# Constant multiplications on TensorE in its pauses, and a store moved ahead of a load, in a two-layer network on 8 cores

**Profile.** The page is one execution under the profiler, slowest core; times in us unless marked ns, Lnnn a source line. Parts: engine busy times, 40 slices in busy tenths (PEclk is TensorE's granted clock), DMA queues, the critical chain, the costliest instruction groups (busy, mean ns, idle before and its releaser), DMA issues. The chain is left out here.

```text
span 326.7 us, 4918 instructions; the slowest of 8 cores (322.0 to 326.7 us)
## 1 busy us (share of the span) xinstructions
PE 279.9 (86%) x1802; PEld 222.8 (68%) x1802; DVE 140.5 (43%) x374; ACT 129.6 (40%) x346; POOL 3.4 (1%) x14
## 2 busy tenths in 40 slices
PE   0699999999979573999999999999930897999994
PEld 0565677677657562999998997999920675756683
DVE  1315456544654588112541173224233278880231
ACT  1344765566556744322222212012020677622230
POOL 0000000000000000000000000000002000000000
PEclk9999999999999777799999999999995599999999
DMA  6999996000000040168669778636954714000000
GB/s 168 296 289 300 341 342 209 0 2 1 2 0 3 0 144 25 64 202 262 203 221 297 272 246 289 204 110 206 322 199 167 289 39 95 0 2 2 0 0 16
DMA packets 13649, 47.61 MB, mean 146 GB/s; under 512 B 1320, under 2 KB 6712, under 8 KB 12344
## 3 DMA queue, kind: packets, MB, share of 16 engines
q1 hardware_dynamic: 13192, 45.99, 43.2%
q10 hardware_dynamic: 432, 1.28, 1.8%
HBM read 47.10 MB, written 0.17 MB: 145 GB/s over the span
## 5 line engine op out<-in xcount | busy, mean ns | idle before, releaser
L981 PE MATMUL banks<-t_kv,t_raw 128*128 128x128 f32 x512 | 64.6, 281 | 6.0 <-PEq L2045 6.0
L981 PEld LDWEIGHTS banks<-t_kv,t_raw 128*128 128x128 f32 x512 | 62.4, 196 | 9.0 <-issue 8.0
L1038 DVE TENSOR_TENSOR t_x_g<-t_x_r,banks 128x256 f32<-128x256 f32 x32 | 13.5, 421 | 68.2 <-ACT t_x_r L1026 68.0
L1026 ACT ACTIVATE t_x_r<-banks 128x256 f32<-128x256 f32 x32 | 12.3, 383 | 72.2 <-PE banks L981 72.2
L993 PE MATMUL banks<-t_raw,t_x_g 128*128 128x256 f32 x128 | 33.0, 381 | 0.1
L553 ACT ACTIVATE t_probs<-banks,t_nb 128x256 f32<-128x256 f32 (+1 forms) x64 | 25.9, 424 | 0.0
L993 PEld LDWEIGHTS banks<-t_raw,t_x_g 128*128 128x128 f32 x128 | 21.9, 191 | 2.1 <-DVE t_x_g L1038 0.5
L487 PE MATMUL banks<-t_hn_t,t_weights 128*128 128x256 f32 x64 | 17.5, 397 | 1.2 <-DVE t_pt_b L590 1.2
L495 PE MATMUL banks<-t_weights,t_o 128*128 128x256 f32 x64 | 16.6, 381 | 0.0
L584 DVE TENSOR_SCALAR t_probs<-t_probs,t_ri 128x256 f32<-128x256 f32 (+1 forms) x64 | 16.1, 316 | 0.6
L574 DVE TENSOR_REDUCE t_nb<-banks 128x2 f32<-128x512 f32 x16 | 11.0, 686 | 11.5 <-PE banks L510 11.5
(11 more groups left out here) (302 smaller groups left out, 477.9 us busy)
## 6 DMA issues: line engine op xcount, KB each, us to landing
t_raw<-in_x_w SPq DMA_DIRECT2D x32, 768.0 KB, 6.3
t_raw<-in_x_w SPq DMA_DIRECT2D x7, 1088.0 KB, 6.4
t_weights<-in_wq_tiles SPq DMA_DIRECT2D x4, 512.0 KB, 12.6
t_weights<-in_wo_tiles SPq DMA_DIRECT2D x4, 512.0 KB, 12.4
t_in_raw<-in_in_w SPq DMA_DIRECT2D x1, 1344.0 KB, 5.7
t_in_raw<-in_in_w SPq DMA_DIRECT2D x1, 1160.0 KB, 13.4
t_x_raw<-in_x_w SPq DMA_DIRECT2D x1, 1088.0 KB, 9.7
t_s_delta<-in_delta SPq DMA_DIRECT2D x1, 1024.0 KB, 6.6
```

The source lines that it names most:

```text
L981: mm = self.nc.tensor.matmul(self.ps_uv[s % 2][:, (i * JS0 + j) * CAP:(i * JS0 + j + 1) * CAP], raw[:, first:first + P], self.buf["x"][:, ...
L1026: self.nc.scalar.activation(self.buf["r"][:, s % 2], self.ps_uv[s % 2][:, 0:JS0 * CAP], ACT.Relu).then_inc(self.relued, 1)
L1038: self.nc.vector.tensor_tensor(self.buf["g"][:, s % 2], self.buf["r"][:, s % 2], self.ps_uv[s % 2][:, JS0 * CAP:], ALU.mult).then_inc(self ...
```

**Old kernel.**

| what | us |
|---|---|
| time, median of 3 runs (lowest to highest) | 328.48 (328.03 to 328.72) |
| the profiled execution's own time | 328.91 |
| its span on the slowest core, core 3 | 326.7 |
| TensorE busy in that span | 279.9 (86%) |
| VectorE busy | 140.5 (43%) |
| ScalarE busy | 129.6 (40%) |

**Task.**

```python
x = L0_attn_x                                   # [4, 256, 256], float32
xn = _layernorm(x, axis=-1)
x = x + _L0_attn_ref(xn, ...) + _L0_ffn_ref(xn, ...)
xn = _layernorm(x, axis=-1)
x = x + _L1_attn_ref(xn, ...) + _L1_ffn_ref(xn, ...)
return x

# inside _L0_ffn_ref
h = x + attention(rmsnorm(x, ln1_w), wq, wk, wv, wo)
return h + moe(rmsnorm(h, ln2_w), gate_w, w1, w2, w3)
```

**Patch.**

`keep_warm` multiplies a 128x128 tile of ones by itself n times into a bank of PSUM that nobody reads. It is called between waits in front of the first block's transposes, in the pause before the second norm's transposes, after the slots, at the end of the second block ahead of the branch, and in front of the third block's transposes. In the SyncE queue `mixer.sp` (the store of the decays and the wait for it) moves ahead of the load of the second mixer's input weights.

```diff
--- before.py
+++ after.py
@@ -77,6 +77,12 @@
     if len(w) == 2:
         return product3(nc, out, *w, *x, start, stop)
     return nc.tensor.matmul(out, w[0], x[0], start=start, stop=stop)
+
+
+def keep_warm(nc, bank, ones, n):
+
+    for _ in range(n):
+        nc.tensor.matmul(bank[:, 0:P], ones, ones, start=True, stop=True)
 
 
 class Chain:
@@ -664,9 +670,9 @@
             later(sp)
             sp.dma_start(k["w_out0"][:], io["out0_w"].rearrange("(k p) n -> p k n", p=P)).then_inc(k["ld_out0"], 16)
 
+            mixer.sp(sp)
             sp.wait_ge(mixer.projected, NT)
             sp.dma_start(k["in_raw"].rearrange("p (k n) -> p k n", k=KH), io["in1_w"].rearrange("(k p) n -> p k n", p=P)).then_inc(k["ld_in1"], 16)
-            mixer.sp(sp)
 
         @block.gpsimd
         def _(pool):
@@ -676,6 +682,12 @@
         @block.tensor
         def _(pe):
 
+            pe.wait_ge(constants, 1)
+            keep_warm(nc, banks[:, 7], k["ones"], 16)
+            pe.wait_ge(ld_x, 16)
+            keep_warm(nc, banks[:, 7], k["ones"], 6)
+            pe.wait_ge(norm_x.counted, TT)
+            keep_warm(nc, banks[:, 7], k["ones"], 4)
             pe.wait_ge(ld_small, 16)
             pe.wait_ge(xn_made, 1)
             turn_rows(pe, banks[:, 0], xn).then_inc(x_turned, 1)
@@ -742,6 +754,10 @@
                 mixer.pe(pe, n)
             pe.wait_ge(mixer.conv_took, 2)
             pe.wait_ge(mixer.dt_took, 1)
+            pe.wait_ge(h_made, 1)
+            keep_warm(nc, banks[:, 7], k["ones"], 8)
+            pe.wait_ge(norm_h.rooted, 1)
+            keep_warm(nc, banks[:, 7], k["ones"], 3)
             pe.wait_ge(t_made, 1)
             turn_rows(pe, banks[:, 0], t_tok).then_inc(t_turned, 1)
             for n in range(6, 8):
@@ -751,6 +767,8 @@
             for n in range(8, NT):
                 mixer.pe(pe, n)
             slots.pe(pe)
+            pe.wait_ge(slots.placed, 1)
+            keep_warm(nc, banks[:, 7], k["ones"], 4)
 
             pe.wait_ge(spread, TT)
             pe.wait_ge(t_los, 1)
@@ -1356,6 +1374,7 @@
                 if s == LAST - 2:
                     mixer.pe_product(pe, 1)
                     mixer.pe_squares(pe)
+            keep_warm(nc, banks[:, 2], k["ones"], 12)
             with pe.If(pe.value_load(k["longest"][0:1], min_val=0, max_val=T) > CAP):
 
                 pe.wait_ge(spread2, TT)
@@ -1871,6 +1890,11 @@
 
         @block.tensor
         def _(pe):
+            keep_warm(nc, banks[:, 2], k["ones"], 6)
+            pe.wait_ge(norm.taken, TT)
+            keep_warm(nc, banks[:, 2], k["ones"], 6)
+            pe.wait_ge(norm.rooted, 1)
+            keep_warm(nc, banks[:, 2], k["ones"], 3)
             pe.wait_ge(xn_made, 1)
             for c in range(KH):
                 for t in range(TT):
```

**Effect.** The kernel now needs 1.3% less time.

| what | before | after |
|---|---|---|
| median time of 4 runs each, taken side by side, us | 328.25 (327.67 to 328.72) | 324.39 (323.95 to 324.73) |
| ratio of the times, 95% interval | | 0.9869 (0.985 to 0.9887) |
| the profiled execution's own time, us | 328.91 | 323.95 |
| its span on the slowest core (core 3 both times), us | 326.7 | 321.8 |
| mean of the spans of the 8 cores, us | 323.9 | 320.4 |

A forecast was written before the change was run, and what follows sets the result against it. The prediction took TensorE's waits for chains of small operations, and the low clock after them, as what the change acts on. Start 2.0, middle 1.7 and last layer 0.4 sum to 4.1 us: 324.4 us, 8 in 10 between 321.5 and 327.6.

The forecast's parts named there:

- first boundary: Boundary behind the first block: no term of its own in the sum; the middle's 1.7 us were taken to arrive.
- last layer: Third block's start: transposes some 1.5 us late, twelve projection records save about 2.5 us, VectorE's chain keeps part; 0.4 us gained.
- Start: First block's start: eight key projection records fall from 3.78 to 2.0 us, transposes add a little; 2.0 us gained, carried on.
- Middle: First block's pause: eleven multiplications fit; projection gives back 1.1 us, transposes and router about 0.6 us; 1.7 us arrive.
- no gap from the router on: First block's middle: VectorE is without a gap from the router to the stage's end, so 1.7 us arrive.
- the moved store frees nothing: Middle: moving the store gains nothing, as its load lands well before the stage ends.
- The rival in the prediction: Clock stays low during added work; first 26 multiplications end 3 us late, only the middle pays; about 332 us; slower 0.10.

**Why the prediction was right, and where it was not.**

The prediction was 324.4 us, a gain of 4.1 us, and the kernel took 324.39 us, 3.9 us less than before. The total and the mechanism in the first block are right, but two steps of the sum missed, the first boundary between the blocks and the last layer: the sum had no term for what the change costs at the two boundaries (0.47 and 1.23 us), and it put the gain of the third block too low by 0.7 us. That the total comes out to 0.01 us is luck, as these misses nearly cancel.

The main cause is TensorE's clock in the first block: with the added multiplications the products behind its two waits run at the high level, 2.4 GHz, instead of the low one, 1.2 GHz. With the multiplications at the start of that block and in its middle, and none elsewhere, the kernel took 0.9867 of the time before (0.9838 to 0.9897), the same as the whole change (0.9869, 0.985 to 0.9887). With the added waits and the moved store but no multiplication it took 1.0004 (0.9989 to 1.0018).

Start, forecast as 2.0 us. Right, and a little more: 2.33 us on the mean of the 8 cores. From the first transposes to the first scores the start became 2.9 us shorter, because the key projection's eight records fell from 3.78 to 1.99 us on the profiled core and those behind it likewise. It gave 0.6 us back, because on six of the 8 cores, all but the two with the latest input, the 26 multiplications end 0.6 to 1.8 us behind the scaled rows. The prediction said that the attention would carry the lead on; it did, as this stage lasts 77.94 us in either kernel. With the start's multiplications alone the ratio was 0.9936 (0.9914 to 0.9958).

Middle, forecast as 1.7 us. Right: 1.79 us. Eight records of the projection fell from 2.99 to 1.89 us, and the router's product comes earlier, so VectorE waits for it 0.50 us instead of 2.03 (mean of the 8 cores). The prediction counted on VectorE to have no gap from the router on. That holds on seven cores; on the profiled one VectorE waited another 0.82 us for TensorE before the change, which is gone too. That the moved store frees nothing was right as well: with the store and the waits alone the middle took 30.74 us, against 30.83 before.

First boundary, for which the sum had no term: it let the 1.7 us of the middle arrive at the end. This step failed. TensorE's clock is low behind this boundary in every kernel, but with the middle's multiplications it stays low for longer, and the stretch behind the boundary grew by 0.47 us. With the middle's multiplications alone it grew by 0.93 us, half of what the middle had gained, and the ratio was only 0.9981 (0.9966 to 0.9997). The low clock accounts for all of it: on each of the 64 cores traced (8 kernels of 8 cores) the stretch is 7.16 us and 0.48 us for each us that the granted clock stands at 0.50 in it, within 0.01 us. That time is 2.9 to 4.2 us on the 32 cores without the middle's multiplications and 3.0 to 5.9 us, 4.7 on the mean, on the 32 with them. One reason shows in the traces: before, on six of the 8 cores, the gathering products ended later, so that TensorE stood idle for 6.0 us ahead of the boundary; with the middle's multiplications it stands idle for 7.6 us on all of them. Where these multiplications are left out, the stretch took 8.71 us on the 18 cores with the short pause and 8.99 us on the 14 with the long one. With them it took 9.41 us (mean of 32 cores) after a pause of the same 7.6 us, and why the clock then stays low for longer is not shown.

Last layer, forecast as 0.4 us. Here the term was mis-sized, on both sides of the boundary that the prediction took as given. Inside the third block the forecast was too small: the transposes start 1.5 us late, as forecast, the twelve records of the projection save 2.7 us, and 1.1 us remain, as VectorE's chain behind them keeps little. But the boundary ahead of the block grew by 1.23 us. The traces show why. The third block begins some 1.6 us after TensorE's queue is done with the branch that ends the second block, and this branch takes that queue 6.8 us on the mean (0.08 us on VectorE). The twelve multiplications stand ahead of it and make it start 1.25 us later; with them left out it starts as early as before the change. So the twelve cost about what the fifteen in front of the third block's transposes give, and together the 27 bring nothing that the time could show: the kernel without them has the same ratio as the kernel with them. The fifteen alone gave 0.9987 (0.9966 to 1.0008); by the mean span of the 8 cores over all executions that is 0.4 us (standard error 0.16).

So the 4.1 us forecast stand against a sum of 2.33 + 1.79 - 0.47 - 1.23 + 1.12 = 3.54 us by the traces. The rival in the prediction, that the clock does not rise during the added work, did not come true: at the start the records double their rate at about 4 us, with the scaled rows due at 9.5 us, and in the third block the granted clock goes from 0.50 to 1.00 just ahead of 250 us, while the added records are still running.

What stays open:

- why the clock stays low for longer behind the first boundary than the pause accounts for;
- what sets the length of TensorE's branch, 5.9 to 8.6 us from core to core. In all 64 traces one 16 KB transfer of an instruction queue falls inside it and ends 0.8 to 1.6 us ahead of its end, so a wait for instructions is likely, but no run tested it;
- why the parts add to less than the whole: by the mean span of the 8 cores over all executions the start alone gives 2.0 us, the middle alone 1.0 us and both together 3.8 us (standard errors 0.1 to 0.3);
- what the four multiplications behind the slots are worth, as no run left them out by themselves.

**What to carry to other kernels.**

Multiplications on a constant pay in a pause that is short and bounded by a chain known to the microsecond, when what follows is a run of products whose end the rest waits for: 41 of the 68 here brought a gain that the time cannot tell from that of all 68. Behind a barrier, where the clock is already low, they start at half the rate and made the work that they were meant to speed up 1.5 us late; 0.8 to 1.1 us of the gain were left in the block. Ahead of a branch they delay TensorE's arrival at it, and the next block waits for that: look at the branch rows of each queue before anything is put in front of one. A lead won in one pause is to be followed through the next one, because a part of it can be given back there.

**What the runs showed of the hardware.**

- The granted clock in the profile is no evidence before its first recorded change: it reads 1.00 from the first microsecond, while the records come at 6 or 7 in a microsecond until about 4 us and at 11 or 12 from then on. The same 128x128 records take 0.226 us each at the low level (3.62 us for 16) and 0.122 us at the high one (1.95 us for 16).
- Later the clock in the profiled executions shows two levels only, 0.50 and 1.00 (1.2 and 2.4 GHz); values between are windows in which it changed, such as 0.66 from 129 to 131 us. The Trainium skill ("TensorE: Matmul & The Clock Gate", Part 1: The HAM clock gate) says that K, the number of every 8 clock pulses that are let through, is 4 or 8 and never between, and these traces agree.
- Four transposes took 0.60 to 0.66 us at the high level and 1.09 to 1.11 us at the low one, so they follow the clock as other products do.
- A branch that is not taken took TensorE's queue 5.9 to 8.6 us (64 cores of 8 kernels), and 0.05 to 0.08 us on VectorE, ScalarE and SyncE. From the last work of a block to the first of the next passed 1.5 us at the first boundary, where the program has no `If`, and 6.4 us at the second before the change.
